# Half of the attention probabilities turned by f32 products with the identity instead of transposes

## The diff under test

In `transpose_probs` the tile with c = 0 is turned by `mm`, a plain f32 matmul whose right side is the identity; the tile with c = 1 keeps `nc.tensor.transpose`. All five engines' sections stay the same otherwise; the strings of turns of TensorE, ScalarE, VectorE and GpSimd are new, with the same number of steps, and SyncE's is kept.

```diff
-PE_TURNS = ("000111010001010110100010110111000001111010001011101000101110100010111010001010111100001010101000"
...
+PE_TURNS = ("000110101000101110100010101110100011011010010101101001010110100101101010010101011100010101010000"
...
-ACT_TURNS = ("010001011100001110110001101000111100001111000011110000110111001001000101100010000000001100100000"
...
+ACT_TURNS = ("010000111100001101101001110001011100010111000101110001011011001100001110000000000100001100100000"
...
-DVE_TURNS = ("000010111100001110100011000110111100001100110011110001000011100111000100101110101100011000111010"
...
+DVE_TURNS = ("000001110100101010101001001011101010101100001101111100010010110101001100010111101000110001011110"
...
-POOL_TURNS = ("010100000011111001100000000000000000000011100001111110110111111111111001111000011111100001111000"
+POOL_TURNS = ("010100011000111001100000000000000000000111000111111110011011101111100111111000011111100001111000"
     "111")
...
                     for j in range(8):
-                        i = nc.tensor.transpose(flat[:, j * P:j * P + P], probs(s, c)[:, j * P:j * P + P], ident)
+                        turn = mm if c == 0 else nc.tensor.transpose
+                        i = turn(flat[:, j * P:j * P + P], probs(s, c)[:, j * P:j * P + P], ident)
                     i.then_inc(sem["probsT_psum"][s], 1)
```

More of the change, by code:

```diff
@@ L33 @@
-ACT_TURNS = ("010001011100001110110001101000111100001111000011110000110111001001000101100010000000001100100000"
-    "100110001100001100001100001001000010101001001100100110011111111111111111111111110110110110001100"
-    "00110001011100010101100111111110000100001001000000000001110111000111111110111111111111")
-DVE_TURNS = ("000010111100001110100011000110111100001100110011110001000011100111000100101110101100011000111010"
[L37 to L41, removed]
@@ L42 @@
-POOL_TURNS = ("010100000011111001100000000000000000000011100001111110110111111111111001111000011111100001111000"
+PE_TURNS = ("000110101000101110100010101110100011011010010101101001010110100101101010010101011100010101010000"
+    "000000000000000000000000000100100100000000011011111101000001100111111011110101010110100010100010"
+    "110001011000101100101101010001000000010100011011000110000010000111110001110111110011101111100111"
+    "111101111101111111101110111111110101111111001111000010100010101100001010111001011111000100010100"
+    "0101000000100100010000000000011111111011111111111111111111111111")
@@ new lines @@
+ACT_TURNS = ("010000111100001101101001110001011100010111000101110001011011001100001110000000000100001100100000"
+    "100110100100100100001100100100001001100111100100110011110011111100111111111111001111011011011000"
+    "00110001011100010110100111111000100010001000100100000000001111111101111110111111111111")
+DVE_TURNS = ("000001110100101010101001001011101010101100001101111100010010110101001100010111101000110001011110"
+    "100011000101110101001100101001111010000000000000000000001111111111111011111001110100000000000000"
+    "011000001100000111000111001001100100101000001110000011100001010011010101000000010110010101101010"
+    "111011101110101101110110101110111010100101111011011101110110011101000001100000111110000010110100"
+    "011000101111110101110000110010111000000000000010100111111110011010111010111111011111111110000111"
+    "110000101111111111")
```

## The program it belongs to

```python
x = _layernorm(x + _L0_attn_ref(x, ...))             # 16 heads, rope, causal
x = _layernorm(x + _L0_xattn_ref(x, ctx_2048, ...))  # 16 heads, own keys and the context's
x = _layernorm(x + _L0_ffn_ref(x, ...))              # 8 experts, top 2
x = _layernorm(x + _L1_attn_ref(x, ...))             # state space scan
x = _layernorm(x + _L1_xattn_ref(ctx_2048, x, mask_BxS2_ik0, L1_xattn_b))  # 8 heads
x = _layernorm(x + _L1_ffn_ref(x, ...))              # self attention, 16 heads, and 8 experts, top 1

# every attention:
scores = jnp.einsum('bhqd,bhkd->bhqk', q, k) / jnp.sqrt(D_K)
attn = jax.nn.softmax(scores, axis=-1)
out = jnp.einsum('bhqk,bhkd->bhqd', attn, v)
```

## Where the time went without the edit

| | us | share of the span |
|---|---|---|
| median of 3 runs | 627.5 | |
| profiled execution | 626.73 | |
| span of the trace | 624.9 | 100% |
| TensorE matmul busy | 487.7 | 78% |
| TensorE weight load busy | 302.3 | 48% |
| VectorE busy | 403.1 | 64% |
| ScalarE busy | 228.8 | 37% |
| GpSimd busy | 154.5 | 25% |
| mean granted TensorE clock | 0.835 | |

### Profiler output for the unedited kernel

One profiled execution on the slowest core, in us unless ns is written; L12 is line 12 of the kernel. 1 busy time (PEld: TensorE's weight loads), 2 busy tenths in 40 slices (PEclk: granted clock), 3 DMA queues, 4 the chain that ended last, 5 costly groups with the idle time before them and its releaser, 6 DMA issues. The chain is left out here.

```text
span 624.9 us, 8683 instructions
## 1 busy us (share of the span) xinstructions
PE 487.7 (78%) x3526; PEld 302.3 (48%) x3526; DVE 403.1 (64%) x650; ACT 228.8 (37%) x330; POOL 154.5 (25%) x122
## 2 busy tenths in 40 slices
PE   6687689898899999699998466657748676697880
PEld 3457367677555654344432122213425565575670
DVE  3963575644454343999979999997967845362331
ACT  3443363433431224334335432331513543454330
POOL 1020300000100003254546663362440022012203
PEclk9986785655689999799989688887869966599986
DMA  8940000000000000000160001000010000103111
GB/s 296 423 181 2 2 1 2 1 2 1 1 1 0 1 0 1 1 0 2 25 243 1 0 1 36 0 1 0 1 36 1 3 1 18 47 5 93 47 35 46
DMA packets 12630, 24.33 MB, mean 39 GB/s; under 512 B 1168, under 2 KB 8464, under 8 KB 12048
## 3 DMA queue, kind: packets, MB, share of 16 engines
q1 hardware_dynamic: 12080, 22.74, 10.1%
q0 software_dynamic: 512, 1.05, 0.6%
HBM read 21.30 MB, written 3.93 MB: 40 GB/s over the span
## 5 line engine op out<-in xcount | busy, mean ns | idle before, releaser
L447 POOL TENSOR_TENSOR KM<-V,BIG 128x1024 f32<-128x1024 f32 x32 | 87.8, 2745 | 102.6 <-ACT V L598 102.4
L1027 PE MATMUL banks<-SPLITS,select_b 96*128 96x512 bf16 (+1 forms) x112 | 45.2, 419 | 46.5 <-DVE KM L918 22.8
L398 POOL TENSOR_TENSOR RS<-VE,minus_half 128x4 f32<-128x4 f32 x16 | 18.3, 1145 | 250.3 <-DVE VE L673 250.3
L1027 PE MATMUL banks<-moe,BIG 128*128 128x128 f32 (+1 forms) x476 | 76.6, 311 | 3.6 <-DVE BIG L1013 3.3
L1027 PE MATMUL banks<-KM,second 128*128 128x512 f32 x128 | 71.7, 689 | 6.9 <-DVE KM L918 6.9
L913 DVE TENSOR_TENSOR_SCAN KM<-KM 128x1024 f32<-128x1024 f32 x32 | 75.6, 2367 | 1.8 <-POOL KM L447 1.7
L1027 PE MATMUL banks<-V,BIG 128*64 128x18 f32 (+2 forms) x1152 | 52.2, 234 | 21.7 <-ACT BIG L492 21.6
L492 ACT COPY BIG<-banks 128x1024 f32<-128x1024 f32 x36 | 36.3, 1011 | 80.1 <-PE banks L1042 80.1
L1027 PEld LDWEIGHTS banks<-V,BIG 128*64 128x64 f32 x1152 | 48.7, 176 | 35.0 <-ACT BIG L492 32.7
L1027 PEld LDWEIGHTS banks<-moe,BIG 128*128 128x128 f32 x476 | 58.9, 195 | 12.9 <-issue 11.4
L689 DVE TENSOR_REDUCE MX<-banks 128x16 f32<-128x1024 f32 (+1 forms) x36 | 43.9, 1218 | 33.0 <-PE banks L1027 32.9
(11 more groups left out here) (177 smaller groups left out, 641.9 us busy)
## 6 DMA issues: line engine op xcount, KB each, us to landing
moe<-in_w_dram SPq DMA_DIRECT2D x8, 512.0 KB, 11.4
KM<-in_ctx_keys_dram SPq DMA_DIRECT2D x2, 1024.0 KB, 16.3
moe<-in_w2b_dram SPq DMA_DIRECT2D x4, 512.0 KB, 7.8
late_x_rows<-in_zeros_dram SPq DMA_DIRECT2D x2, 704.0 KB, 18.7
V<-in_ones_at_dram SPq DMA_DIRECT2D x2, 576.0 KB, 7.2
V<-in_ctx_values_dram SPq DMA_DIRECT2D x2, 576.0 KB, 16.3
mid<-in_mid_dram SPq DMA_DIRECT2D x1, 1128.0 KB, 9.3
V<-in_wide_values_dram SPq DMA_DIRECT2D x2, 544.0 KB, 3.5
```

What stands on the lines that cost most here:

```text
L447: nc.gpsimd.tensor_tensor(states(s, n), key_copies(s, n).unsqueeze(1).broadcast_to([P, 2, TOK]), XU[s], ALU.mult).then_inc(sem["drive_read ...
L1027: return nc.tensor.matmul(out_, lhsT, rhs, start=start, stop=stop, skip_group_check=True)
```

## Forecast, written ahead of the run

TensorE at its lower clock was taken to bound the cross attention. Gains of 14 us there and 8 in the self attentions, less 3 given back by full-clock tiles, net about 19 us: 608 us, range 588 to 638.

## Measured

The kernel now needs 0.78% more time.

The kernel after takes 632.3 us (median of 13 runs, 628.56 to 637.77) against 627.5 us before (13 runs): 1.0078 of the time, 95% interval 1.0049 to 1.0106. It is slower by 0.8%.

A forecast was written before the change was run, and what follows sets the result against it.

The forecast's parts named there:

- The bound: Cross attention: TensorE sets the pace at 1.2 GHz, 10.54 us a super; VectorE busy only 4.8 us, so faster TensorE is felt.
- The clock lifted by products: Attention: a block of full 128x128 f32 products every super was expected to lift most of it to granted clock 1.00.
- The price of a product: Turnings: eight products 1.78 us at full clock against 1.04 for transposes; 18 tiles add 13 us, at half clock 28.
- The gain in the cross attention: Eight supers, three quarters lifted from 10.54 to 7.7 us, the rest 1.6 us dearer: about 14 us saved.
- The gain of the self attentions: Slow ends of the two self attentions: some 8 us saved by the same sum as in the cross attention.
- The new orders I put at nothing either way: New orders of steps across the engines: expected to neither save nor cost time.
- The strongest way to the other side: Products don't lift the clock; 18 tiles pay 1.6 us each, mostly on TensorE's path, 650 us; slower given 0.21.

## Afterwards

### Why the prediction was wrong

**The main cause.** The new orders of steps cost more behind the cross attention than the whole change gains. With the change as it is, but the old orders put back behind the cross attention, the kernel took 617.5 us, 0.9774 of before (0.9714 to 0.9834), against 632.3 us and 1.0078 for the change: 3% by the ratios, 14.8 us by the medians, lie in the later orders alone. The old orders put back only from the end of the scan, that is for the last two attentions and the last experts, gave 621.9 us, 0.9873 (0.9845 to 0.9900), so about two of the three per cent are made there. The traces agree: the second stream, whose end is the end of the kernel, needs 94.5 us for its last two attentions after the change, 85.4 us with the old orders from the end of the scan, and 80.3 us with them from the end of the cross attention. The 14.2 us between the first and the last are about the 14.8 us of the medians; the two traced executions differ by as much again, 13.8 us, in the cross attention, where their steps are the same and the clock was not. In the last super (two tiles of one stream, c = 0 and c = 1) the first stream's experts now go first on ScalarE and TensorE: a table load of 1.28 us, copies and an activation stand between the two tiles, and the super takes 20.5 us for 14.7. The rest, 5.1 us by the traces, lies in the second layer's cross attention (32.4 us for 27.3), which finds the first stream further back after the new orders of the experts and the scan.

**The bound, right.** I said that TensorE sets the pace of the cross attention at its low clock, 1.2 GHz, and that a quicker TensorE would be felt. The granted clock there was 0.62 over 82 us before; products alone, with the old orders, raised it to 0.83 and the attention of the second stream fell from 99.3 to 89.5 us.

**The clock lifted by products, right.** It was 0.94 with products in all tiles. The Trainium skill (TensorE: Matmul & The Clock Gate, Part 4: PE-mode transpose) says that transposes don't engage the full clock, as they don't count as TensorE being busy in the way that matmuls do. The trace agrees: 0.50 with TensorE busy 14.50 of 15.60 us, four tenths of it transposes (three blocks of 1.97 us), and 0.94 with nothing changed but the transposes. Behind a product a transpose does run at the high level, 1.09 us for eight.

**The price of a product, slightly low.** I took 1.78 us for eight at the high clock and 1.6 us extra at the low; they measured 2.05, and 3.78 for 1.97, which is 1.8 extra. My 0.89 us for four was a piece of the chain of waits, which begins only where the piece before it ends; TensorE's timeline has 1.06 us for the same four.

**The gain in the cross attention, too large.** I put every one of its eight supers at the 10.54 us of the one that I read, and three quarters of them at 7.7 us with the products, 14 us won in all. In the same trace six supers took 9.4 us on average, from the scores of this line to those at 137.93, because some of them ran partly at the high clock:

```profile
81.64 1.12 PE L1027 MATMUL banks<-KM,QT 32*64 32x256 f32 x32 [0.74 <-DVE V L770]
```

With products and the old orders they took 8.6 us on average, because half of the eight products still came wholly or partly at the low level. The second stream's cross attention won 9.8 us, about half of it behind the last scores.

**The gain of the self attentions, wrong.** I counted 8 us for the two self attentions. With products in the c = 0 tiles of the cross attention alone the ratio was 0.9847, with products in all c = 0 tiles 0.9890: nothing more. In the last super the product comes after a wait of 3.73 us, was granted the low clock and took 3.8 us.

**The step that failed:** "The new orders I put at nothing either way." They are worth as much as the products or more, and with both signs. Alone, with transposes, they gave 0.9895: the cross attention of the second stream fell from 99.3 to 85.1 us, and all behind it rose from 456.2 to 465.1. Products alone gave 0.9890, some 7 us for the 19 that I forecast, so the sum of the gains had failed too. The two gains don't add up: alone they were 14.2 and 9.8 us in the cross attention, and both together won 3.7, 9.4 and 17.5 us in three kernels' profiled executions. The price of the new orders behind it stays and is larger still with products: 469.7 us after the change, against 458.2 with products and the old orders. Read so, a price of 13.5 us (469.7 for 456.2) and a gain of some 9 us make the 4.8 us by which the change is slower; the 9 us are an estimate, the difference of the two. That the gains don't add up because both shorten the same wait, TensorE at its low clock, is my reading and not shown. The strongest way to the other side that I named, products that don't lift the clock and a kernel of 650 us, is not what happened.

**What stays open.** The split of the 3% between stages: new orders from the scan's end alone cost 0.6% over the products alone, with overlapping intervals. And the size of the gain in the cross attention after the change: the same steps up to its end took 95.6, 89.9 and 81.8 us in three kernels' profiled executions, at granted clocks of 0.73, 0.80 and 0.92 over the same 82 us. What decides the clock there was not tried.

### What to carry to other kernels

A fixed order of steps over two streams is a change in its own right: time it apart from the operation that it was drawn for, and in parts, cutting the strings where both orders have done the same steps. Read it by the path of the stream that ends last: the other stream's work, a table load among it, should not stand between that stream's tiles. Turn by products only where TensorE limits at its low clock, and only as many as pay, since a product at the high clock costs as much as a transpose at the low.

### What the runs showed of the hardware

Eight 128 x 128 f32 products with the identity took 2.05 us at a granted 1.0 and 3.78 at 0.5, eight f32 transposes 1.09 and 1.97. So turning all tiles by products held the clock at 0.94 and still came out level with before (1.0028, 0.9989 to 1.0066). And the granted clock is not a function of the program: over 13 executions of the kernel after its mean went from 0.844, in the longest (637.77 us), to 0.869, in the three shortest (628.56 to 630.07 us). Where the steps up to the end of the cross attention were the same and the waits ahead of most products nearly so (0.50 and 1.45 to 1.55 us), one execution had most products at the low level (3.5 to 3.8 us) and another had most at the high one (2.05), and the cross attention took 95.6 and 81.8 us.
